# Causal mask of the attention scores: probabilities zeroed by GpSimd in place of a mask added by TensorE

### What does this kernel compute?

```python
scores = jnp.einsum('bhsd,bhtd->bhst', q, k) / jnp.sqrt(jnp.asarray(dh, x.dtype))
causal = jnp.tril(jnp.ones((s, s), dtype=bool))
scores = jnp.where(causal, scores, jnp.asarray(-jnp.inf, x.dtype))
attn = jax.nn.softmax(scores, axis=-1)
out = jnp.einsum('bhst,bhtd->bhsd', attn, v)
```

### What does the change do?

TensorE no longer adds the mask to the scores. When the four exponentials of a diagonal tile are done, GpSimd sets the probabilities above the diagonal to zero, with one `affine_select` over the first 128 columns of all four heads (128 partitions x 512 elements, float32, in place), and the value product of a diagonal tile waits for it. In the order of the stream, all four scores of a tile stand ahead of the value product of the tile before it where that one is on the diagonal; so far two or three did. GpSimd's twelve weight pieces of a batch are tied to other tiles (`EXPAND_AT`). The mask matmuls of the max steps stay.

```diff
+EXPAND_AT = (4, 6, 12, 14, 16, 18, 24, 26, 28, 30, 32, 34)
...
+def on_diagonal(tile):
+
+    _, q, u = tile
+    return u >= 4 * q
...
-        before = 2 if mine else 3
+        before = GRP if x and on_diagonal(tiles[x - 1]) else 2 if mine else 3
...
+                        if kind == "score" and step[4] == GRP - 1:
+                            unit += 1
+                            if on_diagonal(step[1:4]):
+
+                                own = probs[:, (unit - 1) % 2, :, 0:P]
+                                pool.wait_ge(exped, g * n_score + GRP * unit + 2)
+                                pool.affine_select(own, own, pattern=[[0, GRP], [1, P]], base=0, channel_multiplier=-1,
+                                                   compare_op=ALU.is_ge, fill=0.0).then_inc(cleared, 1)
...
-                            job, rest = divmod(v % (n_value // BATCH) - 2, 3)
-                            if rest == 0 and 0 <= job < JOBS:
-                                expand_piece(pool, env, g * BATCH + b, job)
+                            if v % (n_value // BATCH) in EXPAND_AT:
+                                expand_piece(pool, env, g * BATCH + b, EXPAND_AT.index(v % (n_value // BATCH)))
...
-                            diag = u >= 4 * q
...
-                            ins = pe.matmul(ps_s[:, s % S_BANKS, 0:width], kb[b][0:S_ROWS, h, u * P:(u + 1) * P],
-                                            qb[b][0:S_ROWS, h, q0:q0 + width], start=True, stop=not diag)
-                            if diag:
-                                ins = pe.matmul(ps_s[:, s % S_BANKS, 0:P], identb[:], mask_k[:], start=False, stop=True)
-                            ins.then_inc(scored, 1)
+                            pe.matmul(ps_s[:, s % S_BANKS, 0:width], kb[b][0:S_ROWS, h, u * P:(u + 1) * P],
+                                      qb[b][0:S_ROWS, h, q0:q0 + width], start=True, stop=True).then_inc(scored, 1)
...
+                            if on_diagonal((b, q, u)):
+                                pe.wait_ge(cleared, g * n_clear + n_clears + 1)
+                                n_clears += 1
```

More of the change, by code:

```diff
@@ L587, in phase_attention @@
         n_score, n_value, n_block = kinds.count("score"), kinds.count("value"), BATCH * QBLK
+        n_clear = 4 * n_block
+        cleared = sem("at_cleared")
         SLOT_KINDS = ("max", "lift", "turn")
@@ L676, in turn @@
                 def turn(g, order):
-                    n_lift = v = 0
+                    n_lift = v = unit = 0
                     for step in order:
                         kind, b, q = step[:3]
+                        if kind == "score" and step[4] == GRP - 1:
[5 more added lines that the diff above has]
+                                                   compare_op=ALU.is_ge, fill=0.0).then_inc(cleared, 1)
                         if kind == "negate":
@@ L745, in turn @@
                 def turn(g, order):
-                    s = k = v = n_lift = n_turn = 0
+                    s = k = v = n_lift = n_turn = n_clears = 0
                     for step in order:
```

### Where does the old version spend its time?

How to read it: one execution, slowest core, us unless ns; L and a number is a source line. 1 busy time by engine, 2 the same in 40 slices (tenths; PEclk the granted TensorE clock), 3 DMA queues, 4 the chain that set the end, 5 groups by cost and what they waited for, 6 DMA issues and landing times. The chain is left out here.

```text
span 2032.3 us, 32784 instructions
## 1 busy us (share of the span) xinstructions
PE 1818.6 (89%) x11313; PEld 1109.0 (55%) x11313; DVE 1182.8 (58%) x1554; ACT 959.0 (47%) x1859; POOL 1046.6 (51%) x1600
## 2 busy tenths in 40 slices
PE   6858999999999999999997663999999999999955
PEld 5733333333333333333332653888888888888845
DVE  5748778687887868787783647333333333333325
ACT  4513566666666666666666520333333333333314
POOL 6524344444254444425435635666666666666625
PEclk9867999999999999999999775999999999999988
DMA  4496246283644628363332730236345563654333
GB/s 154 143 157 115 99 105 171 80 165 100 110 144 105 171 81 162 114 117 124 115 99 93 282 125 16 71 71 196 67 124 151 191 197 70 200 154 110 70 73 111
DMA packets 115207, 254.17 MB, mean 125 GB/s; under 512 B 16142, under 2 KB 63956, under 8 KB 110932
## 3 DMA queue, kind: packets, MB, share of 16 engines
q1 hardware_dynamic: 88924, 205.50, 36.3%
q0 software_dynamic: 26128, 46.59, 10.2%
HBM read 167.06 MB, written 84.97 MB: 124 GB/s over the span
## 5 line engine op out<-in xcount | busy, mean ns | idle before, releaser
L815 ACT ACTIVATE at_probs<-at_ps_s 128x512 f32<-128x512 f32 (+3 forms) x1280 | 595.0, 536 | 387.1 <-PE at_ps_s L761 202.3
L839 DVE TENSOR_REDUCE at_mx<-at_ps_m 128x2 f32<-128x1024 f32 (+3 forms) x640 | 657.9, 1061 | 163.2 <-PE at_ps_m L717 81.2
L717 PE MATMUL at_ps_m<-at_k,at_q 96*128 96x512 bf16 (+3 forms) x1280 | 368.3, 361 | 38.7 <-PEq L309 19.4
L761 PE MATMUL at_ps_s<-at_q,at_k 108*128 108x512 bf16 (+3 forms) x1280 | 370.6, 357 | 21.9 <-DVE at_q L857 11.6
L1423 POOL DMA_INDIRECT mx_got<-xn_d,rows_g x284 | 272.4, 959 | 178.9 <-PE mx_ps_h L1457 103.6
L1464 PE MATMUL mx_ps_x<-w_buf,mx_h_hi 128*128 x1136 | 363.9, 402 | 0.0
L779 PE MATMUL at_ps_o<-at_probs,at_v 128*32 128x512 f32 (+3 forms) x2560 | 303.5, 547 | 3.5 <-ACT at_o_t L823 1.1
L761 PEld LDWEIGHTS at_ps_s<-at_q,at_k 108*128 108x128 bf16 x1280 | 107.6, 98 | 348.1 <-ACT at_probs L815 245.4
L1464 PEld LDWEIGHTS mx_ps_x<-w_buf,mx_h_hi 128*128 128x128 f32 x1136 | 209.0, 189 | 44.7
L1588 DVE TENSOR_TENSOR mx_a_lo<-mx_ps_a,mx_a_hi 128x512 fp32r<-128x512 f32 x71 | 49.1, 692 | 310.5 <-ACT mx_a_hi L1558 310.5
L1464 PE MATMUL mx_ps_x<-w_buf,mx_h_lo 128*128 x568 | 225.2, 396 | 0.0
(11 more groups left out here) (202 smaller groups left out, 2715.1 us busy)
## 6 DMA issues: line engine op xcount, KB each, us to landing
wexp<-ex_out SPq DMA_DIRECT2D x96, 512.0 KB, 2.9
w_buf<-wexp SPq DMA_DIRECT2D x32, 1536.0 KB, 15.0
ex_raw<-win_t SPq DMA_DIRECT2D x80, 256.0 KB, 4.8
ex_taps<-taps_t SPq DMA_DIRECT2D x64, 256.0 KB, 4.5
qk_parts<-pj_part SPq DMA_DIRECT2D x32, 384.0 KB, 2.7
at_q<-qk_parts SPq DMA_DIRECT2D x48, 256.0 KB, 9.2
at_k<-qk_parts SPq DMA_DIRECT2D x48, 256.0 KB, 20.0
mx_got<-xn_d,rows_g POOLq DMA_INDIRECT x284, 2.8
```

What stands on the lines that cost most here:

```text
L717: ins = pe.matmul(ps_m[:, slot, i, 0:width], qb[b][0:QK_ROWS, h, rows:rows + P], kb[b][0:QK_ROWS, h, ch * 512:ch * 512 + width], start=Tru ...
L761: ins = pe.matmul(ps_s[:, s % S_BANKS, 0:width], kb[b][0:S_ROWS, h, u * P:(u + 1) * P], qb[b][0:S_ROWS, h, q0:q0 + width], start=True, sto ...
L815: act.activation(probs[:, unit % 2, h, 0:width], ps_s[:, s % S_BANKS, 0:width], ACT.Exp, scale=SCORE_SCALE).then_inc(exped, 1)
L839: dve.tensor_reduce(mx[:, q % 2, qt, 2 * pair:2 * pair + 2, ch], ps_m[:, slot, :, 0:width], AX.X, ALU.max).then_inc(slot_read, 1)
```

### How long did it take before?

| | |
|---|---|
| median of 3 runs | 2034.14 us (2031.16 to 2037.13) |
| the profiled execution, its own time | 2034.37 us |
| its span in the trace | 2032.3 us |
| TensorE matmul busy | 1818.6 us, 89% |
| VectorE busy | 1182.8 us, 58% |
| GpSimd busy | 1046.6 us, 51% |
| ScalarE busy | 959.0 us, 47% |
| first and last mask matmul of the scores (L764) start at | 171.2 and 1109.2 us |

### Did it help?

Change in run time: +0.49%.

The changed kernel takes 2043.17 us (median of 7 runs, 2037.85 to 2051.66) against 2032.57 us for the kernel before in the same runs: a ratio of 1.0049, 95% interval 1.0032 to 1.0067, so about 10 us slower. The profiled execution took 2040.21 us.

What follows compares the result with a forecast made beforehand. The prediction took TensorE's matmul stream to bound the attention: -29 us for masks, +51 for bank waits, +2 for GpSimd make +24; less 5 for waits already there, 2034 + 19 = 2053 us, between 2026 and 2070.

Steps and rivals of the forecast that it cites:

- 2 us for GpSimd: Attention: 2 us more allowed for group ends and for maxima that GpSimd hands over later.
- The fourth score in a row waits 0.41 us for its bank: Behind diagonal tiles: with three score banks, the fourth score waits for ScalarE; 124 x 0.41 = 51 us more.
- What lengthens or shortens that stream there counts in full: Attention: it runs at the pace of TensorE's nearly gapless matmul stream, so changes to that stream count fully in time.
- both large terms: Attention, TensorE's stream: 512 mask matmuls removed, 29 us less; four scores in a row on three banks, 51 us more.
- allowance of 5: Attention: 5 us taken off because some fours in a row and short stalls stand in the old order already.
- The select is mostly hidden: Diagonal tiles: the last exponential ends some 2 us before TensorE reaches the value product, mostly hiding GpSimd's select, about 1.04 us.
- Slower: Whole kernel: predicted direction, forecast 2053 us against 2034, 19 us more; chance of slower 0.64.
- The way to the other side: Attention: bank waits fall where TensorE waits for VectorE's maxima anyway; 29 less some 10 us, 2015 us; chance of faster 0.22.

### Why the prediction had the direction right and the size wrong

The forecast was 2053 us, 19 us slower: 29 us less because TensorE no longer adds the masks, 51 us more because four scores in a row share three banks, 2 us for GpSimd, less 5 us for waits that were there already. The kernel became 10 us slower (1.0049).

The main cause of that loss is a backlog of GpSimd in the last diagonal block. GpSimd works in the order of its program, and there the first select (the `affine_select` that zeroes a diagonal tile's probabilities) stands behind operations of the next layer norm and behind weight pieces (the expansion of expert weights, three operations each). It starts 7.2 us after its data are ready; TensorE stands still for 7.17 us and goes on at half its clock. With GpSimd's last four pieces cut to 64 of 512 columns and nothing else changed, the attention was 8.9 us shorter and the whole kernel level with the one before, 1.0000 (0.9988 to 1.0012).

In the profiled attention the outcome is the sum of three parts. The new order of the scores without the masks, run without GpSimd's part, costs 12.5 us. GpSimd's new timing takes off 15.2 us (that run against the changed kernel without the backlog). The backlog costs 8.9 us. Together that is 6.2 us. By the ratios of the runs the three parts are about 12.6, 12.6 and 10 us, each uncertain by some 4 us.

Two steps of the prediction failed: that a change to TensorE's stream counts in full, and the 2 us set for GpSimd. Step by step:

- **The fourth score in a row waits 0.41 us for its bank: right.** The changed kernel shows 0.41 us, and over 100 more such waits, 45 to 50 us in all. The make-up given for it does not add up: one score's length (0.39 us) and one exponential (0.60 us) less three issues (0.66 us) is 0.33 us.
- **"What lengthens or shortens that stream there counts in full": wrong, and this mis-sized both large terms.** With the masks left out of the kernel before and nothing else changed, 15.0 us came off, not 29; the weight loads ahead of scores then waited 28 us more for ScalarE. The new order put alone into the kernel before cost 23.6 us, not 51; with the masks out of both kernels it cost 27.6 us (951.6 against 924.0). TensorE's rows fill 96% of the attention before (889.5 of 930 us), but they cover waits: a row lasts from issue to modelled end, and of a wait of 0.41 us only 0.26 us shows as idle.
- **That these two errors hardly show in the sum is luck.** One was 14 us too much gain, the other some 23 us too much loss. Together the two parts cost 12.5 us where the forecast, with its allowance of 5, had 17.
- **"The select is mostly hidden", 2 us for GpSimd: the hiding was right, the term was wrong both ways.** TensorE shows a wait for one of 128 selects; before the other products it shows none, as forecast. The slack of one select was counted, but not what else stands in GpSimd's order; that costs the 8.9 us at the end. And GpSimd's pull on VectorE was put at nothing. At the step to the last query block of a batch VectorE copies maxima for which TensorE waits. The selects put a weight piece off by 0.64 us there, and in seven of the eight batches the copy takes 0.80 us instead of 1.42 us. TensorE's clock fell to half at one of these seven steps, against five in the kernel before. How much this step can be worth was shown with the new order and no masks: narrowing the pieces there alone took 16.2 us off. The selects were not run without the moved pieces; the pieces moved to other tiles without selects gave nothing (0.9999).
- **"Slower" was right, but not by the forecast's sum.** The loss in TensorE's stream is real, 12.5 us, and GpSimd's new timing gives it back; what is left is the backlog, which the forecast did not have.
- **The way to the other side, 2015 us** (bank waits falling where TensorE waits anyway), was there in part: the new order added some 46 us of bank waits to the kernel without masks and 27.6 us of time, so over a third of them replaced other waits.

The split into parts rests on one profiled execution of each kernel. The next stage starts 7.6 us later in the changed kernel's, and the medians differ by 10.6 us; the 3 us between lie within the scatter of executions, and no run explains them.

### What carries over to other kernels?

When work moves to an engine that runs in order, count everything that stands ahead of each new instruction, above all in the last stretch, where other engines have prepared the next stage on it; one late instruction out of 128 cost 8.9 us here. An issue interval saved on the busiest engine is worth what is left after the waits behind it, so run the removal alone before adding its price: here 15 of 29 us were left. And look at what follows a wait of TensorE: at one step here, waits of 1.66 us came mostly with a stretch at half clock, waits of 1.04 us seldom.

### What did the runs show of the hardware?

- A bf16 copy of VectorE within SBUF (12 x 2048) that started 0.39 us into a GpSimd tensor operation took 1.42 us instead of 0.69 us, and ended 0.55 us after the end of that operation. Where it met only the last 0.24 us of one, it took 0.80 us, and GpSimd's next operation took 1.72 instead of 1.26 us. The Trainium skill, "GPSIMD Engine Reference", section "Key points", says that GpSimd shares its SBUF interfaces with VectorE, with contention for instructions of VectorE in a 2-port perf mode or with two SBUF inputs. These traces agree that there is contention; that such a mode is the reason no run here shows.
- At the step from the third to the fourth query block, behind narrow tiles, TensorE waits about 1 us or more for that copy in seven of eight batches. Where it waited 1.66 us, its granted clock was 0.50 for 3.4 or 6.8 us, from within the wait or up to 2 us behind it, at 28 of 35 such steps (the kernel before and four of the runs). Where it waited 1.04 us, this was so at 3 of 14, and where it waited 0.93 us, at none of 7. The wait is not all that counts: at the same step of the eighth batch it was at most 0.44 us, and the clock was at half there in most traces too.
- GpSimd's `affine_select` over 128 x 512 float32, in place, took 0.64 us in most cases. A GpSimd product of that size took 1.04 us with one operand broadcast from a single column and 1.26 us with two full operands.
